# Second experts: at most three indirect gathers in flight on GpSimd, and one semaphore for each gather of finished rows

### Which function is being tuned?

```python
def _L1_ffn_ref(hidden_states, gate_w, w1, w3, w2, e_bias):
    x = hidden_states.reshape(-1, 256)
    scores = jax.nn.sigmoid((x @ gate_w.T).astype(jnp.float32))
    _, topk_ids = jax.lax.top_k(scores + e_bias[None, :], 4)
    topk_w = jnp.take_along_axis(scores, topk_ids, axis=1)
    topk_w = topk_w / jnp.sum(topk_w, axis=1, keepdims=True)
    combine = zeros((T, 32)).at[arange(T)[:, None], topk_ids].add(topk_w)
    g = jnp.einsum('th,ehi->tei', x, w1)
    u = jnp.einsum('th,ehi->tei', x, w3)
    a = jax.nn.silu(g) * u * combine[:, :, None]
    return jnp.einsum('tei,eih->th', a, w2)
...
x = x + jnp.tanh(g_ffn[1]) * _L1_ffn_ref(_layernorm(x, axis=-1), ...)
```

### What was edited?

GpSimd waits before each gather from the fourth of a kind on until the gather three places earlier has landed. For the gathers of finished rows this needs one semaphore for each gather, where a pair of tiles shared one; the readers wait for the single ones. The order of the gathers, their buffers and all other work are as before.

```diff
--- before.py
+++ after.py
@@ -1196,7 +1196,8 @@
     y_raw, y_ready, carrier = sem("e1_y_raw"), sem("e1_y_ready"), sem("e1_carrier")
     y_stored = [sem(f"e1_y_stored{r}") for r in range(RING1)]
     need_raw, need_max, need_ready = sem("e1_need_raw"), sem("e1_need_max"), sem("e1_need_ready")
-    got = [[sem(f"e1_got{k}_{p}") for p in range(NTILE // 2)] for k in range(kk)]
+    got = [[sem(f"e1_got{k}_{i}") for i in range(NTILE)] for k in range(kk)]
+    FLIGHT = 3
     gate_step, added, stored = sem("e1_gate_step"), sem("e1_added"), sem("e1_stored")
     weighed, picked, gates_ready = sem("e1_weighed"), sem("e1_picked"), sem("e1_gates_ready")
     diag_ready, products = sem("e1_diag_ready"), sem("e1_products")
@@ -1258,19 +1259,25 @@
                 if n > 0:
                     pool.wait_ge(x_turned, n)
                     pool.sem_inc(carrier, 1)
+                if j >= FLIGHT:
+                    pool.wait_ge(gathered[(j - FLIGHT) % XRING], (j - FLIGHT) // XRING * 16 + 16)
+                    pool.sem_inc(carrier, 1)
                 pool.indirect_dma_start(out=xg[:, j % XRING, :], out_offset=None, in_=e.xn[1],
                                         in_offset=bass.IndirectOffsetOnAxis(ap=e.token_u[:, j:j + 1], axis=0)).then_inc(gathered[j % XRING], 16)
             pool.wait_ge(need_ready, 1)
             pool.wait_ge(gates_ready, 1)
             pool.sem_inc(carrier, 1)
-            for k in by_expert:
-                for i in range(NTILE):
-                    q = i * kk + k
-                    last_tile = pool.value_load(e.need[0:1, q:q + 1], min_val=RING1 + 1, max_val=NT1 + RING1)
-                    pool.wait_ge(y_ready, last_tile)
+            order = [(k, i) for k in by_expert for i in range(NTILE)]
+            for n, (k, i) in enumerate(order):
+                q = i * kk + k
+                if n >= FLIGHT:
+                    pool.wait_ge(got[order[n - FLIGHT][0]][order[n - FLIGHT][1]], 16)
                     pool.sem_inc(carrier, 1)
-                    pool.indirect_dma_start(out=yg(i, k), out_offset=None, in_=e.y[1],
-                                            in_offset=bass.IndirectOffsetOnAxis(ap=e.slot_u[:, i, k:k + 1], axis=0)).then_inc(got[k][i // 2], 16)
+                last_tile = pool.value_load(e.need[0:1, q:q + 1], min_val=RING1 + 1, max_val=NT1 + RING1)
+                pool.wait_ge(y_ready, last_tile)
+                pool.sem_inc(carrier, 1)
+                pool.indirect_dma_start(out=yg(i, k), out_offset=None, in_=e.y[1],
+                                        in_offset=bass.IndirectOffsetOnAxis(ap=e.slot_u[:, i, k:k + 1], axis=0)).then_inc(got[k][i], 16)
 
         @block.sync
         def _(sp):
@@ -1354,7 +1361,7 @@
                 if i % 2 == 0 and p >= NB:
                     pe.wait_ge(added_pe, p - NB + 1)
                 for n, k in enumerate(ON_PE):
-                    pe.wait_ge(got[k][p], 32)
+                    pe.wait_ge(got[k][i], 16)
                     last = nc.tensor.matmul(multiplied(p)[:, i % 2 * D:(i % 2 + 1) * D], diag[:, i * len(ON_PE) + n, :], yg(i, k),
                                             start=(n == 0), stop=(n == len(ON_PE) - 1))
                 last.then_inc(products, 1)
@@ -1389,7 +1396,8 @@
             act.wait_ge(h_ready, NT1)
             act.wait_ge(y_ready, NT1)
             for p in range(NP):
-                act.wait_ge(got[ON_ACT][p], 32)
+                for i in (2 * p, 2 * p + 1):
+                    act.wait_ge(got[ON_ACT][i], 16)
                 if p >= NB:
                     act.wait_ge(added_act, p - NB + 1)
                 for i in (2 * p, 2 * p + 1):
@@ -1446,7 +1454,8 @@
 
             def last(p):
                 dve.wait_ge(added_pe, p + 1)
-                dve.wait_ge(got[0][p], 32)
+                for i in (2 * p, 2 * p + 1):
+                    dve.wait_ge(got[0][i], 16)
                 for i in (2 * p, 2 * p + 1):
                     v.scalar_tensor_tensor(e.x[:, i, :], yg(i, 0), e.gate[:, i, 0:1], e.x[:, i, :], ALU.mult, ALU.add).then_inc(added, 1)
```

### Where does the old version spend its time?

How to read it: one execution, slowest core, us unless ns; L and a number is a source line. 1 busy time by engine, 2 the same in 40 slices (tenths; PEclk the granted TensorE clock), 3 DMA queues, 4 the chain that set the end, 5 groups by cost and what they waited for, 6 DMA issues and landing times. The chain is left out here.

```text
span 1224.3 us, 24077 instructions
## 1 busy us (share of the span) xinstructions
PE 1130.1 (92%) x7131; PEld 749.4 (61%) x7132; DVE 722.2 (59%) x1949; ACT 599.1 (49%) x1439; POOL 344.6 (28%) x543
## 2 busy tenths in 40 slices
PE   4859999999998888999999999999884899999997
PEld 3749999999997432333333333332263699998996
DVE  5662222222226788888888888886057575554557
ACT  3632122112214525777777777777763533333353
POOL 4012222222211258011011111111000475533675
PEclk9959999999999988999999999999995699999999
DMA  5486666766654434042240403300810599999996
GB/s 173 154 287 212 225 216 224 236 230 218 217 204 144 137 123 55 1 55 29 27 55 2 55 13 43 50 7 2 207 57 15 149 308 301 287 262 246 312 324 201
DMA packets 145918, 185.59 MB, mean 152 GB/s; under 512 B 18279, under 2 KB 120417, under 8 KB 145691
## 3 DMA queue, kind: packets, MB, share of 16 engines
q1 hardware_dynamic: 134442, 153.30, 44.4%
q0 software_dynamic: 11376, 31.08, 8.6%
HBM read 141.29 MB, written 42.83 MB: 150 GB/s over the span
## 5 line engine op out<-in xcount | busy, mean ns | idle before, releaser
L2193 ACT ACTIVATE arena<-ps 128x512 f32<-128x512 f32 (+1 forms) x576 | 301.5, 597 | 118.2 <-PE ps L2101 117.9
L2222 DVE TENSOR_REDUCE arena<-ps 128x1 f32<-128x512 f32 x496 | 318.2, 683 | 59.0 <-PE ps L2060 55.8
L2101 PE MATMUL ps<-arena 99*128 99x512 bf16 (+1 forms) x576 | 215.2, 386 | 3.1 <-ACT arena L2193 2.7
L2060 PE MATMUL ps<-arena 96*128 96x512 bf16 x496 | 195.1, 396 | 4.3 <-DVE arena L2222 2.4
L2101 PEld LDWEIGHTS ps<-arena 99*128 99x128 bf16 (+1 forms) x576 | 56.8, 101 | 172.4 <-ACT arena L2193 138.3
L2090 PE MATMUL ps<-arena 128*17 128x512 f32 (+1 forms) x1152 | 151.6, 598 | 2.1 <-ACT arena L2193 1.0
L1086 PEld LDWEIGHTS ps<-scratch,arena 128*128 128x128 f32 x1248 | 146.8, 193 | 3.7 <-issue 1.8
L1086 PE MATMUL ps<-scratch,arena 128*128 128x128 f32 x1248 | 147.2, 277 | 1.2 <-ACT scratch L1124 1.2
L1317 PE MATMUL ps<-scratch,arena 128*128 128x128 f32 x1140 | 144.3, 277 | 2.1 <-DVE scratch L1439 1.4
L1099 PE MATMUL ps<-arena,scratch 128*128 x624 | 141.0, 379 | 0.0
L1317 PEld LDWEIGHTS ps<-scratch,arena 128*128 128x128 f32 x1140 | 135.9, 193 | 3.4 <-DVE scratch L1439 1.6
(11 more groups left out here) (333 smaller groups left out, 1362.6 us busy)
## 6 DMA issues: line engine op xcount, KB each, us to landing
arena<-in_L_ffn_W SPq DMA_DIRECT2D x47, 1024.0 KB, 5.4
arena<-in_L_ffn_w SPq DMA_DIRECT2D x190, 192.0 KB
y<-arena SPq DMA_DIRECT2D x38, 320.0 KB
y<-ysb SPq DMA_DIRECT2D x95, 128.0 KB
arena<-q_parts SPq DMA_DIRECT2D x96, 64.0 KB, 6.4
arena<-k_parts SPq DMA_DIRECT2D x42, 137.6 KB, 5.3
arena<-y SPq DMA_DIRECT2D x16, 256.0 KB, 5.4
arena<-in_L_ffn_w SPq DMA_DIRECT2D x8, 512.0 KB, 9.5
```

The costliest lines, as they stand in the source:

```text
L2060: nc.tensor.matmul(ps[:, MAXB + pos % NMAXB, :], e.q_aug[u][0:QROWS, c, h, t * P:(t + 1) * P], e.k_aug[u][0:QROWS, h, CL + k * HB:CL + (k ...
L2101: nc.tensor.matmul(ps[0:rows, SB + n % NSB, :], e.k_aug[u][0:AROWS, h, k0:k0 + rows], e.q_aug[u][0:AROWS, c, h, :], start=True, stop=True) ...
L2193: nc.scalar.activation(e.prob[s % 2][0:rows, h, :], ps[0:rows, SB + (s * GH + h) % NSB, :], ACT.Exp).then_inc(p_ready, 1)
L2222: v.tensor_reduce(e.mx[:, c, h, t, k:k + 1], ps[:, MAXB + pos % NMAXB, :], AX.X, ALU.max).then_inc(max_done, 1)
```

### How fast was the old version?

| | us |
|---|---|
| median of 3 runs (1225.58 to 1227.65) | 1226.63 |
| profiled execution, its own time | 1226.5 |
| span of its profile | 1224.3 |
| TensorE busy | 1130.1 (92%) |
| GpSimd busy | 344.6 (28%) |

### What did the forecast say?

GpSimd's gathers of finished rows were taken to bound the end: their last start moves 20 to 21 us later, about 2 us come back, token gathers add nothing; plus 18.5 us, forecast 1245 us, range 1236 to 1254.

### What happened to the run time?

New time over old: 1.0348, so slower.

The kernel takes 1268.93 us (median of 8 runs, 1267.57 to 1273.69) where the one before takes 1227.49 us (1225.58 to 1229.42 in the same comparison): ratio 1.0348, 95% interval 1.033 to 1.0365, plus 41.4 us. The forecast was plus 18.5 us, with a range of 1236 to 1254 us. The profiled span grew from 1224.3 to 1267.9 us, by 43.6 us.

The account below looks back on a forecast made before the run.

Parts of the forecast that it names:

- What bounds the end: After the last token gather, GpSimd's 64 gathers of finished rows, one per 1.25 us from 1136.08 to 1215.31 us, set the pace.
- about 2 us come back: At the end, VectorE, whose last add trailed the last landing, no longer trails it: about 2 us off the loss.
- Landing does not depend on the gathers in flight: Landing takes 4.6 us while weights stream; token gathers one per 2.43 us took 4.8 us as well.
- its light value: Landing of finished-row gathers behind the weight stream: 3.1 to 3.8 us, about 1.35 us each for 27 gathers.
- the rival by which thinner traffic would hide the limit: Landing falls to 3.1 us at once, 1.25 us pace holds, TensorE regains 2 us: 1224.5 us; chance of faster 0.02.
- From a landing to the next start: At the finished-row gathers, an estimated 0.6 us passes from release to next gather; with 4.6 us landing, 1.75 us each.
- Token gathers cost nothing: Token gathers: 4.8 + 0.6 us for three, 1.8 us each, below TensorE's 2.43 us a tile; no cost.

### Why the direction was right and the size wrong

Two terms of the forecast's sum failed. It put 0.6 us between a landing and the next start, where 1.45 us were measured, and it put the limit at the token gathers at nothing, where it cost 10.6 us.

**The main cause.** The change made the kernel 41.4 us slower (1227.49 to 1268.93 us) because GpSimd may start a gather only once the one three places earlier has landed and its sequencer has come round to the next. The round trip, from the start of a gather through its landing to the start that it releases, is shared by three: the gathers of finished rows came 2.20 us apart while the weights still streamed and 1.48 us after that, where the bare issue takes 1.25 us. With the limit at these gathers alone the kernel took 1258.96 us, plus 30.6. The other part comes ahead of them: with the limit at the token gathers alone it took 1238.92 us, plus 10.6. With six in flight instead of three it took 1228.69 us, ratio 1.001 (0.9998 to 1.0022), so the waits and the additional semaphores add nothing that the kernel's time shows. In its profile the gathers of finished rows did take 4.0 us longer than before, which an earlier start and 2 us of slack at the end hid.

**What bounds the end: right after the change, not quite before it.** The forecast said that GpSimd's issue, back to back from 1136 to 1215 us, sets the pace behind the last expert tile, and that a limit there moves the end. It did: TensorE's last tile moved by 2.6 us and the span by 43.6 us. But in the kernel before it was VectorE that ended last, with adds that wait for nothing from 1205.82 us on; GpSimd's last gather landed about 2 us before VectorE came to it. The forecast's "about 2 us come back" is this slack, so its sum has it, though it names GpSimd as the limit.

**Landing does not depend on the gathers in flight: right, but its light value was too high.** The forecast read this from gathers that came only every 2.43 us and landed no faster (4.8 us). After the change landing was 4.7 us under load and 2.7 us behind it; with only two in flight 4.6 and 2.7 us, and the kernel rose to 1302.66 us in its one run. So fewer in flight buy no faster landing, and the rival by which thinner traffic would hide the limit did not come about. Nor did TensorE get back its lost time, as that rival had it: it was busy 56.7 us of 60 in 1090 to 1150 us, before 57.9. For the gathers behind the weight stream the forecast took 3.1 to 3.8 us from the end of the kernel before; there the DMA engines were still busy for 0.62 of the time (1200 to 1224.3 us), after the change for 0.37 (1200 to 1230 us), and landing was 2.7 us, and 3.0 us from 1240 us on.

The Trainium skill, page "DMA: Bandwidth & Descriptors", section "Anatomy of one DMA — SWDGE (gpsimd) path", puts about 2.0 us of fixed time, mostly completion, on such a transfer, plus its bytes at 436 GB/s: by it the 128 KB of one gather take an estimated 2.3 us. The trace is near it under light load, with 2.7 us, and shows twice that figure, 4.7 us, while the weights stream; there the measurement decides. The same page's section "Issuing engines are not separate DMA queues" says that the transfers of all engines share the 16 DMA engines and interleave; in this trace their busy share was 0.93 in 1163 to 1200 us, where landing took 4.7 us, and 0.37 in 1200 to 1230 us.

**From a landing to the next start: 0.6 us in the forecast, 1.45 us measured.** This is the term that was mis-sized for the gathers of finished rows. The forecast took 0.85 us, by which the first token gather came behind what released it, and subtracted the ordinary gap of 0.30 us. But that gap hides work that the sequencer does ahead while the previous gather runs: the same read and wait stood between these gathers before the change, and the gap was 0.30 us. A wait that really blocks takes this away: all that stands behind the wait in program order, here a read of the number of the last tile needed and a second wait, starts only then. In the chain of waits 0.67 us pass up to the last increment and 0.78 us more until the gather begins. With that read put ahead of the wait, the time of three gathers under light load fell from 4.26 us to 3.76 us, which is the bare issue of three, and the kernel took 1260.12 us. Round trips of 4.7 + 1.45 = 6.15 us and 2.75 + 1.45 = 4.2 us give 2.05 and 1.40 us per gather where the forecast had 1.75 and 1.35 us. That the two light figures are so close is luck: a landing taken too long made up for a release taken too short.

Measured were 2.20 and 1.48 us, so these round trips still leave some 7 us of the 110.6 us from the first start to the last. The first three gathers landed slowly (6.4 to 6.9 us), and a late landing holds up all that stand behind it in order, while an early one gains nothing below 1.25 us; what each of these is worth was not taken apart.

**"Token gathers cost nothing": wrong, they cost 10.6 us.** The forecast compared 1.8 us for each gather with TensorE's 2.43 us for each tile and found slack. The 1.8 was right (1.85 us from the 4th gather to the 81st), and TensorE did not starve for it. But it was not TensorE alone that had to be fed: GpSimd issues in order, so its last token gather decides when the first gather of finished rows can start. And in the kernel before GpSimd did not go at TensorE's 2.43 us. It ran ahead, at 1.25 us up to the 31st gather and then at 1.62 us up to the 68th, until its ring of 28 was full, and only from there at 2.43 us. Against this pace 1.85 us is a loss: the 81st gather started at 1109.76 us in place of 1092.37, 17.4 us late.

At 1.85 us it would have made up much of this behind the 68th place. That it didn't is due to the last 15 gathers, for which the forecast's landing of 4.8 us doesn't hold. They belong to tiles without tokens, all of whose indices name one row, and they took 7.1 us to land before (8.2 the last eight) and 6.9 us after. With 0.76 us from release to start this is a round trip of 7.7 us, 2.55 us each; measured were 2.67, more than TensorE's 2.43. With those 15 gathers reading different rows, landing was 4.9 us and they came 2.01 us apart; the gathers of finished rows started at 1142.52 us, and the kernel took 1260.55 us instead of 1268.93. Of the 12.6 us by which the gathers of finished rows started late (1148.67 for 1136.08 us), this takes away 6.2; the other 6.4 are left of the lost run ahead. The split is rough, since it compares two profiled executions whose 81st token gathers lie 3.2 us apart.

**The 2 us that were to come back at the end:** VectorE's last add did come closer to the last gather, 3.24 us behind its start in place of 5.87. But the stretch from that add to the end of the span was 5.4 us where the profiled execution of before had 3.1 us. With six in flight it was 5.0 us, and 5.4 to 5.7 us in the other six kernels that have one semaphore for each gather, so it doesn't come from the pace of the gathers; its cause stays open.

### What carries over to other kernels?

A cap on transfers in flight costs nothing only while round trip divided by cap stays below the pace at which the issuing engine went before, running ahead included, and not only below the pace of the consumer. Take the round trip from one blocked start to the next, landing plus all that the sequencer does behind the wait; here that was 4.2 us under light load and 6.15 us beside the weight stream, so three were too few, and with six the kernel's time was as before. Put reads and address work ahead of such a wait, not behind it. And look at the landing of the last transfers of a queue, not at the median of another stretch: what stands behind them in program order starts late even where their consumer has slack.

### What did the runs show of the hardware?

An indirect gather of 128 rows of 1 KB is slower when all 128 indices name the same row of DRAM: 6.9 us to landing against 4.9 us for the same 15 gathers with different rows, in the same stretch of the kernel. TensorE was busy 59.78 us of 60 (1090 to 1150 us) without the repeated rows, and 56.4 to 58.7 us in the other seven kernels profiled, all of which have them, the kernel before among them with 57.9. That these gathers are what takes its 2 us in 1090 to 1130 us is likely from this, but it was not tried on that kernel, and the way in which they would reach TensorE was not looked into.

GpSimd's instruction ends long before its transfer: 0.95 us against 2.7 us to landing at best. The Trainium skill, page "Perfetto Trace Analysis", section "DMA Instruction — SWDGE (GPSIMD)", says that the profiled end of such an instruction is the last written descriptor and not the data; the trace agrees, since the gather three places later was released 2.8 us after the start and not after 0.95 us (1215.25 to 1218.05 us).
